# Reciprocal root in 10 VectorE operations instead of 12, and the normalizing product on GpSimd instead of VectorE

## What was changed

The seed is formed in one operation (the bits of variance + eps taken as a number, times -0.5, plus a constant) straight into the root's tile. One Newton step with tuned constants (3 operations) and one third-order step (5 operations) follow it instead of three Newton steps. With the addition of eps this makes 10 operations for each half slot instead of 12. The product of the chunk with `scale` moves from the head of VectorE's iteration to the head of GpSimd's. GpSimd writes the low half of chunk t-1 after it, and that of the last chunk at once too.

```diff
-    ROOT_OPS = 12
-    ROOT_AT = (range(1, 7), range(7, 12), (), ())
+    ROOT_OPS = 10
+    ROOT_AT = (range(1, 7), range(7, 10), (), ())
@@ dve_program, root_op
             if k == 1:
                 dve.wait_ge(s["var_read"], n + 1)
-                op = dve.tensor_scalar(seed, var_eps[:].bitcast(mybir.dt.int32), 1, None, ALU.logical_shift_right)
+                if g > 0:
+
+                    dve.wait_ge(s["rstd_stored"], 16 * COPIES * (n - 1))
+                op = dve.tensor_scalar(root.bitcast(mybir.dt.int32), var_eps[:].bitcast(mybir.dt.int32), -0.5,
+                                       float(0x5F1FFFF9), ALU.mult, ALU.add)
             else:
                 dve.wait_ge(s["rstd_step"], (ROOT_OPS - 2) * n + k - 1)
-            if k == 2:
-                if g > 0:
-
-                    dve.wait_ge(s["rstd_stored"], 16 * COPIES * (n - 1))
-                op = dve.tensor_scalar(root.bitcast(mybir.dt.int32), seed, -1.0, float(0x5F3759DF),
-                                       ALU.mult, ALU.add)
-            elif k in (3, 6, 9):
+            if k in (2, 5):
                 op = dve.tensor_tensor(newton[:], root, root, ALU.mult)
-            elif k in (4, 7, 10):
-                op = dve.scalar_tensor_tensor(out=newton[:], in0=newton[:], scalar=-0.5, in1=var_eps[:],
+            elif k == 3:
+                op = dve.scalar_tensor_tensor(out=newton[:], in0=newton[:], scalar=-0.703952253, in1=var_eps[:],
                                               op0=ALU.mult, op1=ALU.mult)
-            elif k in (5, 8, 11):
-                op = dve.scalar_tensor_tensor(out=root, in0=newton[:], scalar=1.5, in1=root,
-                                              op0=ALU.add, op1=ALU.mult)
+            elif k in (4, 9):
+                op = dve.scalar_tensor_tensor(out=root, in0=newton[:], scalar=1.681914091 if k == 4 else 1.875,
+                                              in1=root, op0=ALU.add, op1=ALU.mult)
+            elif k == 6:
+                op = dve.tensor_tensor(newton[:], newton[:], var_eps[:], ALU.mult)
+            elif k == 7:
+                op = dve.tensor_scalar(var_eps[:], newton[:], 0.375, -1.25, ALU.mult, ALU.add)
+            elif k == 8:
+                op = dve.tensor_tensor(newton[:], newton[:], var_eps[:], ALU.mult)
@@ dve_program
-        def normalize(g, t):
-            n = NCH * g + t
-            dve.wait_ge(scale_in[n % SCALES], 16 * (n // SCALES + 1))
-            d = dev_chunk(g, t)
-            dve.tensor_tensor(d, d, scale[n % SCALES][:], ALU.mult).then_inc(s["normed"], 1)
...
             for t in range(NCH):
-                if g >= 0:
-                    normalize(g, t)
@@ pool_program
+        def normalize(g, t):
+            n = NCH * g + t
+            pool.wait_ge(scale_in[n % SCALES], 16 * (n // SCALES + 1))
+            pool.wait_ge(s["dev_ready"], n + 1)
+            d = dev_chunk(g, t)
+            pool.tensor_tensor(d, d, scale[n % SCALES][:], ALU.mult).then_inc(s["normed"], 1)
...
             for t in range(NCH):
                 if g >= 0:
-                    low_h(g, t)
+                    normalize(g, t)
+                    if t > 0:
+                        low_h(g, t - 1)
+                    if t == NCH - 1:
+                        low_h(g, t)
```

More of the change, by code:

```diff
@@ L168, in token_tower @@
     newton = sb("newton", [128, VARS], F32)
-    seed = newton[:].bitcast(mybir.dt.int32)
     SCALES = 3
```

## The program it belongs to

```python
def layer_norm(x, g, b):
    mu = jnp.mean(x, axis=-1, keepdims=True)
    var = jnp.mean((x - mu) ** 2, axis=-1, keepdims=True)
    return (x - mu) * jax.lax.rsqrt(var + EPS) * g + b
h = layer_norm(x @ fc0_w + fc0_b, ln0_g, ln0_b)
for i in range(LAYERS):                       # 4 layers, width 32
    x1 = spectral_conv(h, w1, w2)             # rfft2, 12x12 modes mixed, irfft2
    x2 = jnp.einsum('bchw,oc->bohw', h, conv_w[i]) + conv_b[i]
    h = layer_norm(x1 + x2, ln_g[i], ln_b[i])
    if i < LAYERS - 1: h = gelu(h)
h = gelu(h @ fc1_w + fc1_b); h = gelu(h @ fc2_w + fc2_b); h = h @ fc3_w + fc3_b
```

## The kernel as it stood

| | before |
|---|---|
| median of 3 runs | 1422.17 us (1421.25 to 1427.08) |
| the profiled execution's own time | 1424.47 us |
| span shown in the profile (slowest core; cores 1411.0 to 1422.7) | 1422.7 us |
| busy over the span: PE, DVE, ACT, POOL | 1039.9, 1004.4, 684.8, 574.4 us |
| busy in 400 to 600 us: PE, DVE, ACT, POOL | 167.3, 144.7, 115.1, 86.8 of 200 us |
| busy in 870 to 1070 us: PE, DVE, ACT, POOL | 125.5, 162.6, 100.0, 118.9 of 200 us |

### One profiled run, no edit

One profiled execution on the slowest core, in us unless ns is written; L12 is line 12 of the kernel. 1 busy time (PEld: TensorE's weight loads), 2 busy tenths in 40 slices (PEclk: granted clock), 3 DMA queues, 4 the chain that ended last, 5 costly groups with the idle time before them and its releaser, 6 DMA issues.

```text
span 1422.7 us, 34045 instructions; the slowest of 8 cores (1411.0 to 1422.7 us)
## 1 busy us (share of the span) xinstructions
PE 1039.9 (73%) x14169; PEld 670.5 (47%) x14169; DVE 1004.4 (71%) x1816; ACT 684.8 (48%) x1118; POOL 574.4 (40%) x497
## 2 busy tenths in 40 slices
PE   5387878887788777877888675666657639394848
PEld 2255656666666666756677422222111115353734
DVE  4877678666876678667776689788888836636455
ACT  1356655565556565556556454454545332152211
POOL 2742456223563235443322276365766533031001
PEclk9958989989999899989999877777565655555557
DMA  6243222332222432223232441122221020000000
GB/s 149 57 121 89 57 82 57 92 103 82 66 74 70 124 79 61 56 66 79 67 81 56 113 108 48 41 80 75 72 52 25 1 57 1 0 1 1 0 0 8
DMA packets 81245, 87.31 MB, mean 61 GB/s; under 512 B 48498, under 2 KB 49826, under 8 KB 81092
## 3 DMA queue, kind: packets, MB, share of 16 engines
q1 hardware_dynamic: 81092, 85.14, 22.8%
HBM read 61.64 MB, written 10.89 MB: 51 GB/s over the span
## 4 chain that ended last, share of the span: by engine, by line
PE 35%; DVE 34%; issue 10%; ACT 10%; DMA 5%; POOL 3%; SPq 2%; DVEq 0%; ACTq 0%
PE bank L213 15%; DVE mix_w L958 4%; DVE dev L906 4%; DVE dev L898 3%; PE bank L587 3%; DMA scale<-rstd_dram 3%; DVE newton L877 3%; DVE spec L931 3%; DVE newton L879 2%; PE bank L532 2%; PE bank L1386 2%; ACT dev L746 2%; PE bank L475 2%; DVE rows L951 2%; ACT squares L735 2%
## 5 line engine op out<-in xcount | busy, mean ns | idle before, releaser
L1163 POOL TENSOR_TENSOR hidden<-dev,hidden 128x512 f16<-128x512 f32 x160 | 189.1, 1182 | 471.1 <-ACT hidden L750 471.1
L746 ACT ACTIVATE dev<-dev,shift,gain 128x512 f32<-128x512 f32 x160 | 130.5, 816 | 243.1 <-DVE dev L906 242.1
L898 DVE TENSOR_SCALAR dev<-bank,bias 128x512 f32<-128x512 f32 x160 | 119.5, 747 | 85.0 <-PE bank L213 84.1
L735 ACT ACTIVATE squares<-dev 128x512 f32<-128x512 f32 x160 | 101.0, 631 | 157.6 <-DVE dev L898 156.2
L906 DVE TENSOR_TENSOR dev<-dev,scale 128x512 f32<-128x512 f32 x160 | 144.5, 903 | 15.1 <-DMA scale<-rstd_dram 14.5
L213 PE MATMUL bank<-inv_y,half_inv 104*128 104x256 f16 x768 | 120.8, 297 | 13.2 <-DVE half_inv L888 13.2
L213 PE MATMUL bank<-hidden,conv_w 128*128 128x512 f16 x384 | 122.5, 434 | 0.9 <-DVE dev L898 0.8
L213 PE MATMUL bank<-fwd_y,rows 128*128 128x52 f16 x1536 | 104.9, 222 | 0.1
L213 PEld LDWEIGHTS bank<-fwd_y,rows 128*128 128x128 f16 x1536 | 101.9, 168 | 6.4 <-issue 3.1
L750 ACT ACTIVATE hidden<-dev 128x512 f16<-128x512 f32 x160 | 101.1, 632 | 5.1
L213 PEld LDWEIGHTS bank<-inv_y,half_inv 104*128 104x128 f16 x768 | 86.1, 149 | 35.4 <-DVE half_inv L888 20.5
(11 more groups left out here) (282 smaller groups left out, 2128.6 us busy)
## 6 DMA issues: line engine op xcount, KB each, us to landing
scale<-rstd_dram SPq DMA_DIRECT2D x160, 256.0 KB, 3.8
mix_w<-in_mix_w SPq DMA_DIRECT2D x16, 624.0 KB, 7.4
mix_w<-hidden SPq DMA_DIRECT2D x132, 64.0 KB, 2.0
rstd_dram<-rstd SPq DMA_DIRECT2D x160, 32.0 KB
spec_dram<-stage SPq DMA_DIRECT2D x32, 156.0 KB, 3.4
mixed_in<-spec_dram SPq DMA_DIRECT2D x16, 312.0 KB, 3.5
variants<-hidden SPq DMA_DIRECT2D x60, 64.0 KB, 2.0
hidden<-in_x SPq DMA_DIRECT2D x4, 192.0 KB, 2.7
```

Of the source, the lines that this page charges most:

```text
L735: act.activation(squares[:, (t % SQ) * CHUNK:(t % SQ + 1) * CHUNK], dev_chunk(g, t), ACT.Square).then_inc(s["square_ready"], 1)
L746: act.activation(chunk, chunk, ACT.Gelu if 1 <= P < LAYERS else ACT.Identity, bias=shift[:, P:P + 1], scale=gain[:, P:P + 1]).then_inc(s[" ...
L898: dve.tensor_scalar(dev_chunk(g, t), conv_bank(g, t)[:], 1 / W_SCALE, bias[:, P:P + 1], ALU.mult, ALU.add).then_inc(s["dev_ready"], 1)
L1163: pool.tensor_tensor(state[:, QCOLS + t * CHUNK:QCOLS + (t + 1) * CHUNK], dev_chunk(g, t), state[:, t * CHUNK:(t + 1) * CHUNK], ALU.subtra ...
```

## Expected

No engine alone was taken as the limit: the chain of waits passes between TensorE's matmuls and stretches of VectorE. Terms: 57 + 10 - 20 - 15 - 5 = 27 us gained, so 1395 us, 8 times in 10 between 1367 and 1424.

## On the chip

The edit cost 3.6% of the run time.

| | before | after |
|---|---|---|
| median | 1422.76 us | 1474.84 us (1468.77 to 1478.97) |
| ratio to before | | 1.0357, 95% interval 1.0309 to 1.0406 |
| span of the profiled slowest core | 1422.7 us | 1467.0 us |
| DVE busy, operations | 1004.4 us, 1816 | 924.1 us, 1576 |
| POOL busy, operations | 574.4 us, 497 | 753.0 us, 657 |

The kernel is 52 us slower, though VectorE is busy 80 us less.

The account below looks back on a forecast made before the run.

Parts of the forecast that it names:

- The product leaves the chain, 57 us gained: Where the change acts, VectorE's product with the scale holds 4% of the span in the chain, about 57 us, counted as gained.
- Two root operations less are worth 10 us: On VectorE, two operations less in 40 roots save 30 to 40 us busy, of which 10 us on the chain.
- The root's remaining operations are held 0.1 to 0.15 us more each, 20 us on the chain: VectorE's remaining 360 root operations meet a busy GpSimd more often: 35 to 55 us busy, perhaps 20 us on the chain.
- The product is 0.5 us longer where it is on the chain, 15 us: The product, moved to GpSimd, takes 0.5 us longer where on the chain, once or twice a slot: 15 us lost.
- The low half behind the next product, 5 us: GpSimd's low half, put behind the next product, may hold a slot's transposes, except the last chunk's: 5 us lost.
- The forecast's check of its sum: Where VectorE leads a slot, two products and some root operations leave: 1.5 to 2 us a slot over 20 slots.
- The way to the other side: VectorE's SBUF operations held through nearly all GpSimd's added 190 us, low halves late: about 1435 us; slower at all, 0.15.

## Looking back

### Why the prediction was wrong

The forecast was 27 us faster, 1395 us; the kernel is 52 us slower.

**The main cause** lies in the moved product, not in the root: with the new root alone the kernel took 1414.4 us against 1422.5 us, so the product's move costs some 60 us. It costs in two places, by two mechanisms. The first place is the last three slots, in which the output head runs. There GpSimd's fixed order puts a chunk's product behind the head's low halves of the iteration before, and those behind VectorE's casts. ScalarE, which needs the product next, waits 120.6 us for it in those slots, up to 7.4 us at once, against 97.0 us before. With the product one chunk further ahead in GpSimd's order that wait was 8.7 us and the kernel took 1439.5 us, and with only the 24 products of those slots back on VectorE it took 1445.2 us.

The second place is the slots before them. There the product and the low half follow each other on GpSimd without a pause, and a VectorE operation between SBUF tiles that comes in meanwhile can be held on past the end of the GpSimd operation that it met, over the next one or two (4.15 us for an operation of 0.22 us). The copies behind it, on which TensorE waits, come late with it. With a pause of about 0.15 us between any two of GpSimd's operations, in the same order, the middle stretch, from slot 2 to slot 16, took 646.8 us instead of 666.7 us (before: 643.5 us). With the pauses in slots 1 to 15 and the earlier product in slots 16 to 19, and all 160 products still on GpSimd, the kernel took 1419.2 us (the kernel before, measured beside it: 1424.1 us), within 5 us of the new root alone.

**"The product leaves the chain, 57 us gained": wrong, and the decisive step.** The product holds 4% of the chain before and 3% after, on the other engine: whoever needs it still waits for it. A share in the chain is a gain only if the work is dropped, or put where it is ready earlier, and this move made it later in the head's slots. With this term at nothing, the forecast's own sum would have been 30 us slower, 1452 us; the other 23 us are costs that it had too small. Even with the pauses and the earlier product, VectorE's freed time gave nothing over the whole: the kernel stayed 5 us above the new root alone. The middle stretch was 12 us longer than with the new root alone (644.5 against 632.5 us, medians of the cores), and the last part, from slot 16 to the end, 10 us shorter.

**"Two root operations less are worth 10 us": right.** The new root alone gave 8 us (ratio 0.9942, 0.9924 to 0.996).

**"The root's remaining operations are held 0.1 to 0.15 us more each, 20 us on the chain": right in kind and on the chain, small in the mean.** They grew from 0.44 to 0.65 us, 0.21 us each; the pauses gave back 20 us in the middle stretch. What was missed is the form. Before, a root operation waited for the rest of one GpSimd operation, in one case of two, and took 1.99 us at most. The product fills GpSimd's pauses, so some wait for two to four operations; 13 lasted over 2.5 us. The Trainium skill, "SBUF — State Buffer", section "SBUF: two separate sides", says that a VectorE operation with two SBUF inputs and a GpSimd operation that reads SBUF exclude each other for a whole instruction. The traces agree (beside a GpSimd operation of 1.76 us a root operation took 1.81 us instead of 0.22 us), and show more: where GpSimd's next operation began at once, the wait ran on over it in 214 of 802 cases.

**"The product is 0.5 us longer where it is on the chain, 15 us": the length right, the cost mis-sized.** Free, the product takes 1.27 us instead of 0.68 us; in the mean, 1.29 us instead of 0.90 us. In the head's slots that is the least of it: what counts there is when GpSimd comes to it. The part of the span that begins in the slot before them lost 25 us, and the 24 products put back on VectorE gave back 30 us.

**"The low half behind the next product, 5 us":** no sign of more at the transposes, where TensorE's wait for low halves was 15.9 us before and 15.7 us after. But the low half itself came to hold 3% of the chain, as part of GpSimd's runs; what that costs by itself was not separated.

**The forecast's check of its sum** by 1.5 to 2 us a slot over 20 slots gives 30 to 40 us, not the 27 us that it was said to agree with, and it has the same fault: it counts VectorE's time saved, and not GpSimd's in its place.

**The way to the other side** named in the forecast, VectorE held through nearly all of GpSimd's new time, in the head's slots above all, with the low halves late, was priced at 1435 us. Holding was a cause, but in the middle stretch. In the head's slots it was GpSimd's order: there the pauses gave back nothing (the last part took 665.2 us with them, 661.4 us without). The two together made 1475 us.

Three things stay open. With the product one chunk earlier the last part was shorter than it ever was on VectorE (627.5 us against 636.2 us before), so some of the 34 us gained there is not the undoing of a loss; how much was not separated, beyond the 24 us by which that part fell with the product back on VectorE. In the middle stretch the 12 us that remain against the new root alone have no cause shown. And it is not known what lets a held VectorE operation in at one end of a GpSimd operation and not at another, when the next one begins at once.

### What to carry to other kernels

When work moves to an idler engine, ask first what stands ahead of it in that engine's order and what that waits for: 24 of 160 products placed behind the head's low halves cost 30 us. Then look for the pauses on GpSimd: at every one of them a waiting VectorE operation between SBUF tiles got in, and filling them cost some 20 us in the middle stretch. A share in the chain of waits is not a gain if the same wait will then be for another engine.

### What the runs showed of the hardware

A VectorE operation held by GpSimd is not always let in where that GpSimd operation ends. The 128x64 operation that came in 0.04 us after a 1.77 us GpSimd operation had begun, with a 1.26 us and a 1.15 us one right behind it, took 4.15 us; it got in ahead of a fourth that followed as closely. Over the eight cores it was held on at 214 of the 802 ends with no pause behind, and at none of the 432 with one; the pause of 0.08 us between the two halves of the mode splitting was enough. With pauses of 0.14 us or more between nearly all of GpSimd's operations, no root operation lasted over 2.26 us on the slowest core. Single-input operations between SBUF tiles are held too (the 128x64 tensor_scalar: median 0.20 us, longest 4.60 us), while the 128x512 tensor_scalar out of PSUM took 0.73 to 0.75 us throughout. GpSimd did the fp32 128x512 product in 1.27 us (median), against 0.68 us on VectorE.
